# Graph layer and routed expert layer on one core: scatters spread out, graph phase reordered, two xhat tiles on ScalarE

## What was changed

- Scatters: scattered_by(c) says how many tiles are out after iteration c, ten in three iterations instead of twelve, and the rest goes out in the expert phase (five per quad for four quads, then one per quad), with stores four quads behind. The rows ring grows from 6 to 12 slots; token numbers are added once per ring slot.
- Order: PE and ScalarE take relu(cur) in front of normalize1(nxt), mix the next group at the end of an iteration, and gate a group one iteration earlier. VectorE takes the low part of x2hat inside the statistics and the statistics of x later.
- ScalarE makes two of four xhat tiles (one before).
- The list of tiles is made in single steps spread over iterations; EARLY_GROUPS is 22 (24 before). The three joint iterations become a written-out join.

```diff
-DVE_TILES = 3
+DVE_TILES = 2
+UR = 12
-EARLY_GROUPS = 24
+EARLY_GROUPS = 22
+STORE_LAG = 4
+def scattered_by(c):
+    even = 10 * (min(c, JOIN - 1) - 3) // 3
+    joined = 5 * max(0, min(c - JOIN + 1, STORE_LAG))
+    return max(0, min(TILES - E, even + joined + max(0, c - JOIN + 1 - STORE_LAG)))
 # SP
-                if isinstance(k, int) and c == GROUPS - 1:
+                if isinstance(k, int) and c == GROUPS - 2:
                     sp.wait_ge(listed, 1)
                     table_written(sp, EARLY_GROUPS)
 # GpSimd, graph phase
-                if g := group(k, c - 4):
-                    scatter(g)
+                for tile in range(scattered_by(c - 1), scattered_by(c)):
+                    scatter(tile)
+                if UR <= c + 1 < GROUPS:
+                    number(Step(UA, 0, c + 1))
 # GpSimd, expert phase
+            for n in range(SCATTERING):
+                for tile in range(scattered_by(JOIN + n - 1), scattered_by(JOIN + n)):
+                    scatter(tile)
+                if n >= STORE_LAG:
+                    store(quad(0, n - STORE_LAG))
 # PE body(k, c)
-                x2_transposes(two); adj_transposes(cur); gate(three); mix(cur); logits(three)
-                hidden_chunk(two, 0); hidden_chunk(two, 1); linear(cur)
-                hidden_chunk(two, 2); hidden_chunk(two, 3); ranks(three)
+                hidden_chunk(two, 0); logits(three); hidden_chunk(two, 1); adj_transposes(nxt)
+                linear(cur); hidden_chunk(two, 2); hidden_chunk(two, 3); ranks(three)
+                x2_transposes(one); mix(nxt); gate(two)
 # ScalarE body(k, c)
-                x2_copy(two); adj_copy(cur); logits_copy(three); mixed_copy(cur); gelu(two, 0)
-                normalize1(nxt); gelu(two, 1); relu(cur); gelu(two, 2); gelu(two, 3)
+                logits_copy(three); gelu(two, 0); gelu(two, 1); adj_copy(nxt); relu(cur)
+                normalize1(nxt); gelu(two, 2); gelu(two, 3); x2_copy(one); mixed_copy(nxt)
 # VectorE body
-                statistics(nxt, one, four, Step(UA, k, c + 1).n)
-                if isinstance(k, int) and c == GROUPS - 1:
-                    make_list(0, EARLY_QUADS, False)
-                if two:
-                    low2(two)
+                statistics(nxt, one, two, four, c + 1)
+                list_early(c, 0)
                 ...
                 if far:
                     degrees(far)
+                if far:
+                    x_statistics(far)
                 choose_and_normalize(three, nxt, one)
 # VectorE, expert phase
-                if isinstance(k, int) and c == GROUPS + 4 - JOIN:
-                    make_list(EARLY_QUADS, QUADS, True)
+                if isinstance(k, int) and 1 <= c < 5:
+                    for i in range(4 * (c - 1), min(4 * c, 14)):
+                        list_part(i, EARLY_QUADS, QUADS, True)
```

More of the change, by code:

```diff
@@ L15 @@
+import itertools
 from contextlib import ExitStack
@@ L124, in moe_gnn_kernel @@
         agg = sb("agg", [P, T, D])
-        rows = sb("rows", [P, UA, T, ROW])
+        rows = sb("rows", [P, UR, T, ROW])
         x2hat = sb("x2hat", [P, T, D])
@@ L288, in phase_a @@
                 body(0, c)
[L290 to L294, removed]
         def phase_b(eng, body):
-            for c in range(GROUPS + 4 - JOIN, B_LOOP):
+            for c in range(1, B_LOOP):
                 body(0, c)
@@ L369, in body @@
                         load_tiles(sp, Step(UB, 0, n), range(T))
-            def body_b(k, c):
-                if isinstance(k, int) and c == UB - 1:
+            phase_a(sp, body)
+            for n in range(UB, QUADS):
+                q = Step(UB, 0, n)
+                if n == EARLY_QUADS - 4:
                     fill(sp, range(E))
+                if n == EARLY_QUADS:
                     sp.wait_ge(listed, 2)
-                if isinstance(k, int) and c == B_LOOP - 1:
                     sp.wait_ge(fill_in, 16 * (1 + E))
                     table_written(sp, GROUPS)
[L378 to L386, removed]
+                sp.wait_ge(res_ok, T * (n - UB + 1))
+                load_tiles(sp, q, range(T))
         @block.gpsimd
@@ L426, in powers2, with number, scatter @@
                 pool.wait_ge(stat, g.n + 3)
-                pool.tensor_tensor(rows[:, g.slot, :, C_RSTD], pow_in[:, 0:T], minus_half[:, 0:T], ALU.pow
+                pool.tensor_tensor(rows[:, g.n % UR, :, C_RSTD], pow_in[:, 0:T], minus_half[:, 0:T], ALU.pow
                                    ).then_inc(pow2, 1)
[L430 to L443, removed]
+            def number(g):
+                s = g.n % UR
+                pool.wait_ge(scattered[s], 16 * T * (g.n // UR))
+                pool.tensor_tensor(rows[:, s, :, C_TOK], rows[:, s, :, C_TOK], ring_tokens[:], ALU.add
+                                   ).then_inc(numbered, 1)
+            def scatter(tile):
+                n, t = divmod(tile, T)
+                if t == 0:
+                    pool.wait_ge(row_ok, n + 1)
+                    after(pool, numbered, n - UR + 1)
+                pool.indirect_dma_start(table, bass.IndirectOffsetOnAxis(ap=index[:, n % UR, t:t + 1], axis=0),
+                                        rows[:, n % UR, t], None).then_inc(scattered[n % UR], 16)
+            for c in range(A_FIRST, JOIN):
+                if g := group(0, c + 1):
                     powers1(g)
-                if g := group(k, c - 1):
+                if g := group(0, c - 1):
                     powers2(g)
-                if g := group(k, c - 4):
-                    scatter(g)
-                if isinstance(k, int) and c == 0:
+                for tile in range(scattered_by(c - 1), scattered_by(c)):
+                    scatter(tile)
+                if UR <= c + 1 < GROUPS:
+                    number(Step(UA, 0, c + 1))
+                if c == 0:
                     pool.wait_ge(ffn_in, 16 * 4)
@@ L465, in store @@
                     pool.indirect_dma_start(
-                        out_rows, bass.IndirectOffsetOnAxis(
-                            ap=token[:, q.slot, t:t + 1], axis=0),
+                        out_rows, bass.IndirectOffsetOnAxis(ap=token[:, q.slot, t:t + 1], axis=0),
                         result[:, q.slot, t], None, bounds_check=last_token, oob_is_err=False,
                     ).then_inc(stored[q.slot], 16)
[L471 to L477, removed]
+            for n in range(SCATTERING):
[3 more added lines that the diff above has]
+                    store(quad(0, n - STORE_LAG))
+            first = SCATTERING - STORE_LAG
+            trips = (QUADS - 1 - first) // UB
+            with pool.Fori(0, trips) as k:
+                for j in range(UB):
+                    store(Step(UB, k, first + j))
+            for n in range(first + UB * trips, QUADS):
+                store(quad(0, n))
             for s in range(UB):
@@ L564, in body @@
             def body(k, c):
-                cur, two, three = (group(k, c + d) for d in (0, -2, -3))
+                nxt, cur, one, two, three = (group(k, c + d) for d in (1, 0, -1, -2, -3))
                 if two:
[L567 to L575, removed]
+                    hidden_chunk(two, 0)
                 if three:
@@ L578, in body @@
                 if two:
-                    hidden_chunk(two, 0)
                     hidden_chunk(two, 1)
+                if nxt:
+                    adj_transposes(nxt)
+                if isinstance(k, int) and c == 0:
+                    fold_transpose()
                 if cur:
                     linear(cur)
-                if isinstance(k, int) and c == JOIN:
-                    yhat_transposes(Step(UB, 0, 0))
                 if two:
@@ L587, in body @@
                     hidden_chunk(two, 3)
-                if three and not (isinstance(k, int) and c >= JOIN):
+                if three:
                     ranks(three)
+                if one:
+                    x2_transposes(one)
+                if nxt:
+                    mix(nxt)
+                if two:
+                    gate(two)
             def yhat_transposes(q):
@@ L655, in body_b, with join @@
                     expert(prev, 3, expert_column(pe, prev, 3))
+            def join(g30, g31, q0, q1):
+                hidden_chunk(g31, 0)
+                logits(g30)
+                hidden_chunk(g31, 1)
+                yhat_transposes(q0)
+                hidden_chunk(g31, 2)
+                hidden_chunk(g31, 3)
+                ranks(g30)
+                hidden_b(q0, 0)
+                gate(g31)
+                yhat_transposes(q1)
+                hidden_b(q0, 1)
+                logits(g31)
+                hidden_b(q0, 2)
+                hidden_b(q0, 3)
+                ranks(g31)
             phase_a(pe, body)
-            both(body, body_b)
+            pe.wait_ge(listed, 1)
+            join(group(0, GROUPS - 2), group(0, GROUPS - 1), quad(0, 0), quad(0, 1))
             phase_b(pe, body_b)
@@ L725, in body @@
             def body(k, c):
```

(152 more changed lines are left out.)

114 lines of the change are left out of this document (43 added, 71 removed).

## What the kernel has to compute

```python
def graph(xn, adj, W, b):
    d = adj.sum(-1) ** -0.5                       # inf -> 0
    norm = adj * d[:, :, None] * d[:, None, :]
    return relu(einsum('bnm,bmo->bno', norm, xn @ W.T + b))
def ffn(xn, W1, b1, Wg, bg, Wd, bd):              # 512 hidden, 8 experts
    H = gelu(xn @ W1 + b1)
    probs = softmax(H @ Wg + bg); e = argmax(probs)
    return probs[e] * (H @ Wd[e] + bd[e])
x = x + graph(layernorm(x), adj, ...)
x = x + ffn(layernorm(x), ...)
```

## Where the time went without the edit

| What | us |
|---|---|
| Time, median of 3 runs | 537.32 |
| The profiled execution: its own time; its span | 535.9; 534.0 |
| Busy in the span: PE; VectorE; ScalarE; GpSimd | 485.8; 434.7; 329.9; 365.2 |
| Chain that ended last: PE; GpSimd; issue; VectorE | 46%; 28%; 15%; 6% |
| 45 to 255 us (210 us), busy: PE; VectorE; ScalarE; GpSimd | 199.52; 197.56; 160.80; 180.86 |
| Graph iteration: first hidden chunk start to second (157.33, 158.13) | 0.80 |
| Graph iteration: x2hat transposes start to adjacency's (153.20, 153.67) | 0.47 |
| Gelu of the graph phase, mean; copy of x2hat (L711) | 0.696; 0.63 |
| Scatter to the table (L439), mean; issue idle before one | 1.020; 0.30 |
| Expert phase: GpSimd starts a quad's stores at 405.37 and 412.17 | 6.80 apart |

### One profiled run, no edit

The page is one execution under the profiler, slowest core; times in us unless marked ns, Lnnn a source line. Parts: engine busy times, 40 slices in busy tenths (PEclk is TensorE's granted clock), DMA queues, the critical chain, the costliest instruction groups (busy, mean ns, idle before and its releaser), DMA issues.

```text
span 534.0 us, 14762 instructions
## 1 busy us (share of the span) xinstructions
PE 485.8 (91%) x3329; PEld 395.7 (74%) x3330; DVE 434.7 (81%) x2015; ACT 329.9 (62%) x692; POOL 365.2 (68%) x419
## 2 busy tenths in 40 slices
PE   2599999999999999999787998999999999999992
PEld 2477676676776766766554897999999999999992
DVE  5889999999999999999865678777777777777762
ACT  1467877877877778778565555555555555555550
POOL 3236888888888888888844676466566566665664
PEclk9989999999999999999989999999999999999997
DMA  9923243233333233311134232333222232332110
GB/s 227 277 80 100 75 113 110 85 111 104 89 111 100 87 116 97 93 39 38 43 87 94 69 91 82 91 97 87 77 80 80 82 82 82 83 88 71 36 40 15
DMA packets 68978, 48.17 MB, mean 90 GB/s; under 512 B 9011, under 2 KB 64567, under 8 KB 68928
## 3 DMA queue, kind: packets, MB, share of 16 engines
q1 hardware_dynamic: 58976, 29.73, 22.5%
q0 software_dynamic: 8448, 17.52, 9.5%
q10 hardware_dynamic: 1504, 0.35, 0.3%
HBM read 29.42 MB, written 18.66 MB: 90 GB/s over the span
## 4 chain that ended last, share of the span: by engine, by line
PE 46%; POOL 28%; issue 15%; DVE 6%; ACT 2%; DMA 1%; DVEq 0%; POOLq 0%; SPq 0%; ACTq 0%
POOL table L439 15%; POOL pow_out L422 9%; PE ps_h L608 6%; PE ps_h L610 6%; PE ps_h L609 6%; PE ps_a L622 5%; PE ps_f L622 5%; PE ps_g L622 5%; PE ps_u L622 5%; PE ps_x L597 3%; POOL rows L427 2%; POOL rows L436 1%; ACT hidden L718 1%; PE ps_g L543 1%; PE ps_f L503 1%
## 5 line engine op out<-in xcount | busy, mean ns | idle before, releaser
L465 POOL DMA_INDIRECT out_dram<-result,token x136 | 135.1, 993 | 52.9 <-issue 28.2
L439 POOL DMA_INDIRECT table<-rows,index x128 | 130.5, 1020 | 37.7 <-issue 35.1
L759 ACT ACTIVATE hidden_q<-ps_h,b_col 128x512 f32<-128x512 f32 x136 | 93.4, 687 | 94.2 <-PE ps_h L610 94.2
L718 ACT ACTIVATE hidden<-ps_h,b_col 128x512 f32<-128x512 f32 x128 | 85.1, 696 | 37.9 <-PE ps_h L533 37.6
L422 POOL TENSOR_TENSOR pow_out<-pow_in,minus_half 128x8 f32<-128x8 f32 x32 | 53.4, 1670 | 30.4 <-DVE pow_in L899 29.8
L531 PE MATMUL ps_h<-x2hat_hi,w_hi 128*128 128x512 f32 x128 | 57.2, 447 | 10.6 <-issue 5.4
L608 PE MATMUL ps_h<-yhat_hi,w_hi 128*128 128x512 f32 x136 | 65.0, 478 | 1.5 <-issue 0.9
L503 PEld LDWEIGHTS ps_f<-adj_t,xhat 128*128 128x128 f32 x256 | 32.6, 199 | 33.0 <-issue 30.7
L610 PE MATMUL ps_h<-yhat_hi,w_lo 128*128 128x512 f32 x136 | 53.9, 396 | 0.0
L609 PE MATMUL ps_h<-yhat_lo,w_hi 128*128 128x512 f32 x136 | 53.5, 393 | 0.0
L532 PE MATMUL ps_h<-x2hat_lo,w_hi 128*128 128x512 f32 x128 | 51.5, 403 | 0.0
(11 more groups left out here) (140 smaller groups left out, 1170.9 us busy)
## 6 DMA issues: line engine op xcount, KB each, us to landing
rows_b<-table SPq DMA_DIRECT2D x136, 69.5 KB, 1.9
x_in<-in_x_dram SPq DMA_DIRECT2D x32, 256.0 KB, 3.2
adj_in<-in_adj_dram SPq DMA_DIRECT2D x32, 256.0 KB, 3.7
out_dram<-result,token POOLq DMA_INDIRECT x136, 2.3
wd_sb<-in_L_ffn_Wd_dram SPq DMA_DIRECT2D x4, 512.0 KB, 8.0
table<-rows,index POOLq DMA_INDIRECT x128, 2.6
table<-filler SPq DMA_DIRECT2D x9, 69.5 KB
bd_all<-in_L_ffn_bd_dram SPq DMA_DIRECT2D x1, 512.0 KB, 6.2
```

Of the source, the lines that this page charges most:

```text
L439: pool.indirect_dma_start(table, bass.IndirectOffsetOnAxis(ap=index[:, g.slot, t:t + 1], axis=0), rows[:, g.slot, t], None).then_inc(scatt ...
L465: pool.indirect_dma_start(out_rows, bass.IndirectOffsetOnAxis(ap=token[:, q.slot, t:t + 1], axis=0), result[:, q.slot, t], None, bounds_ch ...
L718: act.activation(hidden[:, c], ps_h[c % 2][:], ACT.Gelu, bias=b1_col[:, c:c + 1]).then_inc(h_sb, 1)
L759: act.activation(hidden_q[:, q.slot2, c], ps_h[c % 2][:], ACT.Gelu, bias=b1_col[:, c:c + 1]).then_inc(bh_sb, 1)
```

## A guess before measuring

The prediction took GpSimd to pace the graph phase, with a new loop of PE, ScalarE and VectorE limiting the gain. 537.3 us less 3 (graph phase) and 7 (join) gave 527.3 us; forecast 527 us, range 517 to 537.

## On the chip

The kernel now needs 1.8% less time.

The changed kernel takes 527.45 us, median of 4 runs (527.03 to 528.13), against 537.42 us (536.41 to 537.72, with a fourth run of the kernel before): 9.97 us less, ratio 0.9819 with a 95% interval of 0.9802 to 0.9836. The profiled execution took 528.13 us, with a span of 526.2 us.

What follows compares the result with a forecast made beforehand.

Steps and rivals of the forecast that it cites:

- The total, 527 us: Whole kernel: 537.3 - 3 - 7 = 527.3 us, predicted as 527 us, 0.84 for faster by over 0.2%.
- What bounds the graph phase: Graph phase: GpSimd sets the pace, the next power following the last scatter at once, one iteration 8.06 us.
- The new order closes a loop of 7.9 to 8.1 us: Graph phase: PE, ScalarE, VectorE's low part and handoffs make 8.1, perhaps 7.9 us; gain 0.1 us an iteration, 3 in all.
- The feared 8.4 us: Graph phase: ScalarE loop costs 8.4 us, 9.5 us more over 27 iterations, ending about 540 us; 0.12 for slower.
- GpSimd needs some 7.2 us an iteration: Graph phase: scatters thinned from 4 to 3.33 an iteration cut GpSimd's round by about 0.9 us, to some 7.2 us.
- The join gives back 7 us: Between phases: spreading both lists and loading first quads earlier gives 6.6 us, a higher clock some 0.5 us more.
- two windows of 7 us: Join: PE busy 3.40 us from 262 us and 4.00 from 290 us, where first and second lists were said to be made.
- only 0.5 us was allowed: Join: some 0.5 us gained from the higher clock between the two windows, where 0.85 was granted.
- The backlog of stores is gone before the end: Expert phase: five scatters, or four stores and one scatter, take GpSimd 6.6 to 6.9 us beside a 6.80 us quad.

## Afterwards

### Why the prediction was right, and where its steps missed

The main cause of the gain is the join of the two phases. From the relu of the last group but one to the eighth quad the changed kernel takes 63.14 us where 74.43 us went before: 11.3 us less, more than the 10 us by which the kernel as a whole got faster, since its end got 6.2 us longer. About half of that is the two lists of tiles that VectorE used to make in one serial piece each. Put back in the changed kernel, the lists cost 6.2 us in that stretch (4.5 early, 1.7 late), of which 1.3 us come back in the three iterations in front of it, which then hold no list steps; the median time rose by 3.4 us (4.1 us when each of the two is set against the kernel before on its own chip). With the early list alone taken apart in the old kernel, the time fell from 537.34 to 532.71 us. The other 5 us of the join lie in the rest of its rewriting: the joint order of the engines, written out by hand, and the smaller early list. One piece of them can be named: in the old order PE stood 2.61 us until VectorE had worked out token indices of the last groups, and still 2.52 us with the early list taken apart. In the new order it doesn't, even with both lists in one piece. The rest wasn't taken apart and stays open.

**The total, 527 us, was met (527.45 us), but by two misses of opposite sign, so that it came this close is luck.** The join was mis-sized by 4.3 us, and a cost of 6.2 us at the end of the program wasn't foreseen.

**What bounds the graph phase: right.** GpSimd's powers and four scatters set the old iteration of 8.06 us. With four scatters put back in the new kernel, the iteration rose from 7.99 to 8.14 us.

**The new order closes a loop of 7.9 to 8.1 us, so thinner scatters pay little (3 us forecast): right.** The loop runs from PE's two hidden chunks and linear layer over relu, two xhat tiles, two Gelus and a copy on ScalarE to VectorE's low part and back. The chain of waits shows it at 7.97 us; 26 iterations gave 2.1 us, with the steps of the early list in three of them. The feared 8.4 us, which would have made the kernel slower, didn't come. With one xhat tile taken off ScalarE, iterations with three scatters took 7.64 us. So moving a tile to ScalarE, which is idle for a third of the time, lengthened the loop that binds. The time that it freed on VectorE bought little: the iteration with four scatters took 8.2 us and not 8.46.

**GpSimd needs some 7.2 us an iteration: near as an average (7.4 us), and misleading.** It hands out three, three and four scatters and is busy about 7.0, 7.0 and 8.2 us. The iteration with four is longer than the loop, and the loop beside it has no slack to win that back. In the changed kernel the difference is small, 8.2 against 7.97 us. With the third xhat tile back on VectorE it ate most of the gain: that kernel took 526.14 us, which the intervals don't tell from 527.45 us.

**The join gives back 7 us: the term that was mis-sized, 11.3 us.** The forecast added PE's idle time in two windows of 7 us and gave both to the lists. The first was read rightly: the early list took 4.1 us of VectorE, and PE waited 3.6 us. But after that wait PE also ran at a lower granted clock (0.68 from 265.6 to 271 us, an estimated 1.7 us of its 5.33 busy us), for which only 0.5 us was allowed. The second, 4.00 of 7 us from 290 us, was misread. No list is made there: the late one was made from 318.19 to 321.3 us, and the window held the wait of 2.61 us for the token indices. The rest of the rewritten join removed it, so the 3.0 us came in for another reason than the forecast's, and the late list came on top: put back, it cost 1.7 us. And the 21 us between the two windows, in which PE was busy 18.3 us, held waits of the old joint order too. By the Trainium skill, TensorE: Matmul & The Clock Gate, section "What's actually happening", the clock is throttled by default and activity releases it. The traces agree: with the lists put back the granted clock was 0.54 over 6.5 us after the stall, and without the stall it was 1.00.

**The backlog of stores is gone before the end, so the end costs nothing: the first half is right, the second wrong.** GpSimd waits for results again from 391 us on, and the last quad is stored as promptly as before. But from the last store to the end of the program 10.97 us passed, not 4.75. In the trace that is one more GpSimd instruction, a DRAIN at the end of its program that the views leave out, of 9.22 us instead of 3.02. It comes with one order of scatters and stores: eleven of the late scatters to the table go out singly, each in between the stores of two quads to the output. With the 32 late scatters all ahead of the first store it took 3.34 us and the kernel 521.09 us. With 20 more scatters already in the graph phase and the last 12 ahead of the stores it took 3.34 us too (525.17 us); with eleven of those 12 between the stores 9.22 us (531.72 us). The old profile gave no sign of it: there one block of four scatters stood behind the first four stores, and the instruction took 3.02 us.

### What to carry to other kernels

A serial piece of small operations between two phases can cost more than its length (here 4.1 us of VectorE and 5.3 us of the stretch): the engine behind it idles, and here TensorE then ran at a lower granted clock. Take it apart into steps over earlier iterations, but look for the fixed place where another engine waits for it. Before an idle window is put down to a piece of work, find that work in the window's own rows. Before unloading an engine that binds, add up the next loop in program order across all engines, with whole scatters and not their average; and after moving work to the end of a program, measure the distance from the last useful instruction to the end of the span.

### What the runs showed of the hardware that was not expected

GpSimd's last instruction, a DRAIN, lasts one of three times, to the nanosecond the same within each. It is 3.017 us in the kernel before and its two variants with lists taken apart; these issue 124 scatters, four stores, four scatters and then the other stores. It is 3.344 us in the two kernels that issue all scatters ahead of the first store. It is 9.224 us in all four that issue 117 scatters first and then eleven single ones, each between the stores of two quads: the changed kernel, the ones with three xhat tiles on VectorE or the lists in one piece, and the one that moved only these scatters. All the kernels issue the same 128 scatters and 136 stores. It comes after the stores have landed, 1.5 us after the last store's row ends. So scatters between stores don't lengthen it as such, as one block of four didn't. Whether their number counts, or how often the two alternate, wasn't tried, and why the instruction takes this long isn't shown by a trace.

By the Trainium skill, Perfetto Trace Analysis, section "DMA Instruction — SWDGE (GPSIMD)", the profile ends such a DMA when its descriptors are made, not when the data has moved. The traces agree: a store is 0.98 us long in the timeline and lands a median of 2.3 us after its issue. So the 4.75 us that end the kernel before hold the landing of the last store as well as GpSimd's last instruction.
